# A message-passing kernel on one core: eight of 49 destination blocks take their neighbour sums from gathered rows in all three layers, not from a count panel

## The chip, the core and the metric

One core of one Trainium2 chip. Times are device microseconds (us) of one execution of the whole kernel; the figure compared is the median over runs. A profile is one further execution, taken by the hardware profiler. Engines: PE is TensorE (PEld its weight loads), DVE is VectorE, ACT is ScalarE, POOL is GpSimd, SP is SyncE, which here issues DMAs only.

## What is computed

A graph of 6250 nodes with 128 features and 106250 edges (two directions of 50000 random pairs and one self loop for each node), sorted by destination, and 32 attributes for each edge. Three layers of messages, then an attention layer over the same edges:

```python
for l in range(3):                      # L0: the part that the change touches
    m = concatenate([x[src], x[dst], edge_attr], axis=1)
    m = m @ Wm[l].T + bm[l]
    x = leaky_relu(segment_sum(m, dst), 0.01)
x = layernorm(x0 + leaky_relu(x, 0.01))
h = x @ W                               # L1: attention
e = leaky_relu((h @ att_src)[src] + (h @ att_dst)[dst], 0.2)
alpha = softmax of e over the edges of one dst
x = layernorm(x + segment_sum(alpha * h[src], dst) + bias)
```

The sum of messages is linear, so the kernel needs for each destination the sum of `x[src]` over its edges, its degree, and the sum of its edge attributes.

## The kernel before

The nodes are padded to 49 blocks of 128 (`NB`). Features are held as two f16 parts (high and low) whose products are added up in f32. The program is one list of instructions for each engine, in an order written out by hand; semaphores join them. It runs in these stages.

**Preparation (to about 77 us).** Sorts out where each block's edges begin (`first`), makes keys for the edges, and forms `zs`: for every source node the product of its features with the first layer's source weights, as high and low f16.

**Counting (77 to about 580 us), which is also layer 1.** One step for each destination block `o`. DVE makes one-hot matrices in four batches (`one_hots`, L670 and L672, in a ring of NV = 4 batches); PE multiplies them in 8 units of 4 matmuls (`count`, L746); ACT copies each unit from PSUM into `stage` (L795). That gives the block's count panel: 128 x 6272 counts, f16, how often each source feeds each destination. SP stores it to `counts` in HBM (1568 KB). PE, ten units (1.25 blocks) later, multiplies the panel with `zs` in 8 parts of 6 or 7 matmuls of 256 columns (`sums`, L760): the layer-1 sum of the block. Beside that, `ea_step` (L680, L685, L690, steps 0 to 4 of a block) adds up the block's edge attributes on DVE, from rows that POOL fetches with an indirect DMA (`eg`, a ring of two blocks, L640); `add_up` (L700, L704, L706) finishes block o - 2. POOL also fetches, once for each of 12 quads (L643), the source and destination of the edges of one block (`gpairs`, 19 tiles of 128 edges), for the attention. On DVE the order within one block is: batch 0, `ea_step` 0, batch 1, step 1, batch 2, step 2, `add_up` part 0, step 3, batch 3, step 4, `add_up` part 1. POOL's L640 for block o + 1 waits until DVE has done step 4 of block o - 1.

**Layers 2 and 3 (to 898 and to about 1245 us).** 13 groups: twelve of four blocks and one of one, in loops. SP reads the four panels in 7 pieces (`piece`, 896 KB each, `read`), one reader buffer for each piece. PE does 98 matmuls for each group, 49 source blocks by high and low, 14 for each piece, 512 columns wide (L1191, L1193), and between the pieces the node steps of the group before: `degrees` after piece 0, `linear` after piece 1, `turn_rows` after 3, and in layer 3 `turn_x1` after 5 and `h_rows` after 6. DVE (`node_steps`) and ACT (`take`) do the elementwise part of them. `linear` waits for `l_xd`, which DVE makes (L1027) as the first instruction of a group's node steps, after the last of the group before.

**Attention (1245 us to the end).** The same panels, in a quad scheme: quad q has blocks 4q to 4q + 2 from panels (`dense`), and block 4q + 3, of twelve quads, from gathered rows: POOL issues 19 indirect DMAs (L1651), each of 128 rows picked by `gpairs`, and PE multiplies them with one-hots of the edges' destinations. So the panel of a block 4j + 3 is read by layers 2 and 3 only.

## Time and profile before

| | us |
|---|---|
| median of 3 runs | 1780.01 (1779.45 to 1782.97) |
| the profiled execution | 1780.12 |
| its span, first to last instruction | 1778.4 |

| engine | busy us | share of the span |
|---|---|---|
| PE | 1619.3 | 91% |
| DVE | 1177.8 | 66% |
| ACT | 910.7 | 51% |
| POOL | 371.5 | 21% |

The time is that of a whole execution; the span leaves out 1.7 us around it. Busy shares are means over stages with different limits, so each stage is read by itself. Issuing a DMA counts as busy for POOL's indirect ones only. Matmuls overlap in the pipeline, so PE shows busy nearly all the time while any stream of them runs.

### The profile page before, as it was taken

What the parts mean: (1) busy time and instruction counts of PE and PEld (TensorE: products, weight loads), DVE (VectorE), ACT (ScalarE), POOL (GpSimd) and SP (SyncE); (2) the same over time, 40 slices, a digit from 0 to 9 for tenths busy, and PEclk for the clock granted to TensorE, in tenths of its full rate; (3) what the DMA queues carried; (4) which work ended last, traced back from release to release, by engine and by line L of the source; (5) the groups of instructions that cost most, each with busy time, mean ns of one, the idle gap of its engine ahead of it and who ended that gap; (6) DMA issues with size and microseconds to landing.
All of it is one profiled execution on the core that took longest, in us unless ns stands there. A gap on an engine that the chain in (4) does not pass through costs nothing. (4 is left out here: it accounts for less than half of the span.)

```text
span 1778.4 us, 31214 instructions
## 1 busy us (share of the span) xinstructions
PE 1619.3 (91%) x11427; PEld 1116.1 (63%) x11427; DVE 1177.8 (66%) x2419; ACT 910.7 (51%) x1787; POOL 371.5 (21%) x334
## 2 busy tenths in 40 slices
PE   5499999999999799999979999998189999999995
PEld 4377777777777344444444444444078888888884
DVE  7899999999998201100022333333689999999996
ACT  3377777777776300000021111111479888888885
POOL 6222201000010000000000000000027666665660
PEclk9689999999999899999989999999589999999998
DMA  3166565656655887888569888982587766766661
GB/s 132 55 222 246 216 246 212 241 223 229 236 219 216 290 274 252 256 272 252 172 230 297 282 272 272 285 270 78 189 245 230 228 206 213 223 215 209 200 200 51
DMA packets 193010, 393.58 MB, mean 221 GB/s; under 512 B 11593, under 2 KB 171927, under 8 KB 186224
## 3 DMA queue, kind: packets, MB, share of 16 engines
q1 hardware_dynamic: 140756, 306.33, 50.7%
q0 software_dynamic: 19424, 66.16, 12.2%
q10 hardware_dynamic: 32700, 19.37, 3.6%
q8 instruction: 80, 1.31, 0.3%
q14 instruction: 50, 0.41, 0.1%
HBM read 296.88 MB, written 94.92 MB: 220 GB/s over the span
## 5 line engine op out<-in xcount | busy, mean ns | idle before, releaser
L1191 PE MATMUL wide<-l_piece,l_x_hi 128*128 128x512 f16 (+1 forms) x1274 | 460.9, 369 | 7.6 <-DMA l_piece<-counts 7.6
L1193 PE MATMUL wide<-l_piece,l_x_lo 128*128 128x512 f16 (+1 forms) x1274 | 460.3, 369 | 0.0
L1651 POOL DMA_INDIRECT acc<-weighted_rows,edge_pairs x196 | 230.6, 1177 | 906.0 <-DMA weighted_rows<-att_wh 768.4
L1856 PE MATMUL bank<-att_wh,shared 128*128 128x258 f16 x2352 | 396.4, 274 | 0.0
L795 ACT CAST count_stage<-wide 128x784 f16<-128x784 f32 x392 | 318.1, 813 | 140.1 <-PE wide L746 138.1
L1856 PE MATMUL wide<-att_wh,shared 128*128 128x258 f16 x1274 | 336.3, 275 | 38.6 <-DVE shared L1730 33.9
L1913 ACT ACTIVATE att_steps<-feat,att_steep_src 128x384 bf16<-128x384 f32 (+1 forms) x637 | 325.8, 589 | 30.6 <-DVE shared L1730 30.1
L760 PE MATMUL bank<-zs,count_stage 128*128 128x256 f16 x2401 | 334.0, 273 | 0.0
L1856 PEld LDWEIGHTS bank<-att_wh,shared 128*128 128x128 f16 x2352 | 230.6, 98 | 31.2
L760 PEld LDWEIGHTS bank<-zs,count_stage 128*128 128x128 f16 x2401 | 230.9, 97 | 26.2
L746 PE MATMUL wide<-shared 128*128 128x196 f16 x1568 | 206.8, 254 | 31.3 <-DVE shared L672 23.4
L1191 PEld LDWEIGHTS wide<-l_piece,l_x_hi 128*128 128x128 f16 x1274 | 125.5, 99 | 149.0 <-issue 21.7
L1193 PEld LDWEIGHTS wide<-l_piece,l_x_lo 128*128 128x128 f16 x1274 | 125.6, 99 | 138.4 <-issue 10.5
L670 DVE TENSOR_TENSOR shared<-edge_keys,iota_pairs 128x1568 f16<-128x1568 f16 x196 | 188.7, 963 | 1.3 <-issue 1.3
L746 PEld LDWEIGHTS wide<-shared 128*128 128x128 f16 x1568 | 133.1, 99 | 84.5 <-DVE shared L672 79.0
L1027 DVE TENSOR_TENSOR l_xd<-feat,wide 128x512 f32<-128x512 f32 (+1 forms) x26 | 17.0, 654 | 221.3 <-PE wide L1135 221.3
L1856 PEld LDWEIGHTS wide<-att_wh,shared 128*128 128x128 f16 x1274 | 123.4, 98 | 62.9 <-issue 30.5
L1730 DVE TENSOR_TENSOR shared<-shared,att_steps 128x1536 f16<-128x1536 f16 (+3 forms) x182 | 148.4, 815 | 12.0 <-PE bank L1856 9.7
L1733 DVE TENSOR_TENSOR shared<-shared 128x1536 f16<-128x1536 f16 (+3 forms) x182 | 149.9, 823 | 6.3
L640 POOL DMA_INDIRECT count_eg<-in_ea,first_edge x49 | 48.8, 995 | 427.6 <-DVE count_eas L690 403.7
L672 DVE TENSOR_TENSOR shared<-edge_keys,iota_pairs 128x1024 f16<-128x1024 f16 x196 | 133.1, 679 | 0.0
L1030 DVE SCALAR_TENSOR_TENSOR l_y<-wide,feat 128x512 f32<-128x512 f32 (+1 forms) x26 | 17.2, 661 | 138.3 <-ACT feat L917 138.3
(250 smaller groups left out, 1507.7 us busy)
## 6 DMA issues: line engine op xcount, KB each, us to landing
l_piece<-counts SPq DMA_DIRECT2D x168, 896.0 KB, 4.9
counts<-count_stage SPq DMA_DIRECT2D x49, 1568.0 KB, 7.0
shared<-counts SPq DMA_DIRECT2D x84, 672.0 KB, 4.4
weighted_rows<-att_wh SPq DMA_DIRECT2D x7, 906.5 KB, 12.0
table_h<-l_hrow ACTq DMA_DIRECT2D x12, 264.0 KB, 3.7
l_piece<-counts SPq DMA_DIRECT2D x14, 224.0 KB, 2.5
acc<-weighted_rows,edge_pairs POOLq DMA_INDIRECT x196, 3.8
shared<-in_x ACTq DMA_DIRECT2D x12, 256.0 KB, 5.9
```

Source lines behind the costliest of these rows:

```text
L670: nc.vector.tensor_tensor(cols[:, v, :, :, :], key[:, 0, :, :].unsqueeze(2).to_broadcast([P, BG // 2, CW, 2]), iota2[:].unsqueeze(1).to_br ...
L672: nc.vector.tensor_tensor(lows[:, v, :, :, :], key[:, 1, :, :].unsqueeze(2).to_broadcast([P, BG // 2, P, 2]), iota2[:, 0:P, :].unsqueeze(1 ...
L746: mm = nc.tensor.matmul(wide[n % 2][:, g * 256:g * 256 + CW], lows[:, b % NV, m // 2, :, m % 2], cols[:, b % NV, m // 2, :, m % 2], start= ...
L760: mm = nc.tensor.matmul(got[:, 0:2 * D], stage[:, o % NS, b * P:(b + 1) * P], zs[:, b, :, :].rearrange("p k f -> p (k f)"), start=(b == 0) ...
L795: nc.scalar.copy(to[:, u, :, :, :], wide[n % 2][:].rearrange("p (g n) -> p g n", g=UG)[:, :, 0:CW].rearrange("p g (b w) -> p g b w", w=GW) ...
L1191: nc.tensor.matmul(bank[v][:, 0:n * P], x_hi[:, blk_h, :], moving, start=(blk_h == 0), stop=False)
L1193: mm = nc.tensor.matmul(bank[v][:, 0:n * P], x_lo[:, blk_h, :], moving, start=False, stop=(blk_h == NB - 1))
L1651: pool.indirect_dma_start(edge_row(i).bitcast(I32), None, wtab, bass.IndirectOffsetOnAxis(ap=gpairs[:, j, t, 0:1].bitcast(U32), axis=0)).t ...
L1730: nc.vector.tensor_tensor(pos, p_in, steps[:, s % NV, 0:n, 0:hn, :].rearrange("p s b n -> p s (b n)"), ALU.min).then_inc(pos_ready, 1)
L1733: nc.vector.tensor_tensor(masks[:, s % NV, 1, 0:n, 0:hn, :].rearrange("p s b n -> p s (b n)"), p_in, pos, ALU.subtract).then_inc(rest_read ...
L1856: mm = nc.tensor.matmul(bank[2 * (d + 1) + kind][:, 0:2 * HE], masks[:, s % NV, kind, d, h, :], wh[:, b, kind * 2 * HE:(kind + 1) * 2 * HE ...
L1913: st = nc.scalar.activation(steps[:, s % NV, 0:n, h, :], row_q, ACT.Relu, bias=steep_src[:, b:b + 1], scale=STEEP)
```

## The change

Blocks 4j + 3 of the eight quads j = 1, 2, 4, 5, 7, 8, 10, 11 (`LG`) get no count panel; the other 41 (`DENSE`) keep theirs. In what follows they are the gathered blocks.

- Preparation: SP also stores `zs` to a table in HBM, `ztab[0]`, one row of 512 bytes for each node (7 DMAs).
- Counting: for a gathered block there are no `one_hots` batches, no `count`, no ACT copies, no store. POOL issues 19 indirect DMAs of 128 rows from `ztab[0]`; DVE makes one one-hot (`edge_onehots`); PE does 19 matmuls of 256 columns in place of 49. The rows go to a ring in unused memory (`homes`, 18 rows). `gpairs` are fetched one quad ahead.
- Layers 2 and 3: the high and low parts move into one tile `x2`, which SP stores to `ztab[l]` between the reads of the first and the second group; groups are now the attention's quads (group q has block 4q - 1 and 4q to 4q + 2), all 13 written out. In the eight groups with a gathered block the streamed matmuls are 384 columns wide (128 in the last group), and after pieces 2 to 6 PE does the gathered block's 38 matmuls of 128 columns (`edge_sums`), with rows that POOL has fetched into `rows16` (one set of 19).
- The attention does the same as before; two of its semaphores are shared, so their targets are offset.

```diff
+    LG = [j for j in range(NJ) if j % 3]
+    DENSE = [o for o in range(NB) if (o + 1) % GQ or o // GQ not in LG]
+    EP = 4
+    NEP = -(-(GT + 1) // EP)
...
+                    for c in range(PC):
+                        sp.wait_ge(z_lo, min(NR, -(-(c + 1) * PH // 2)))
+                        sp.dma_start(ztab[0][c * PH * P:(c + 1) * PH * P, :].rearrange("(k p) f -> p k f", p=P),
+                                     zs[:, c * PH:(c + 1) * PH, :, :].rearrange("p k h f -> p k (h f)")).then_inc(ztab_out, 16)
...
+                homes = [a[:].bitcast(F16) for a in (src, dst)] + [shared[:, at:P * NCC - 2 * D].bitcast(F16)]
+                homes = [a[:, r * 2 * D:(r + 1) * 2 * D] for a in homes for r in range(a.shape[1] // (2 * D))]
...
-                        for o in range(NPAN):
+                        def attributes(o):
                             if o >= 2:
                                 pool.wait_ge(eas_ready, o - 1)
                             pool.indirect_dma_start(eg[:, o % 2, :, :].rearrange("p s f -> p (s f)"), None, ea,
...
+                        def edge_rows(g, i):
+                            ring = min(GT, len(homes))
+                            for t in range(i * EP, min(GT, (i + 1) * EP)):
+                                k = g * GT + t - ring
+                                if k >= 0:
+                                    pool.wait_ge(edges_used, k // GT * NEP + k % GT // EP + 1)
+                                pool.indirect_dma_start(edge_row(g, t), None, ztab[0],
...
+                        for o in range(NPAN):
+                            if o + 1 < NPAN:
+                                attributes(o + 1)
+                            j, i = o // GQ, o % GQ
+                            if i == 0 and j < NJ:
+                                pool.wait_ge(pairs_in, 16 * (j + 1))
+                            if i == 0 and j + 1 < NJ:
+                                edge_ends(j + 1)
+                            if j in LG:
+                                for part in ((0, 1), (2, 3), (), (4,))[i]:
+                                    edge_rows(LG.index(j), part)
...
+                        def one_hots(o, i):
+                            if o not in DENSE:
+                                if i == 1:
+                                    edge_onehots(o)
+                                return
...
+                                nc.tensor.matmul(got[:, 0:D], eaT[:, o * P:(o + 1) * P], w0es[:], start=False, stop=False)
+                            for t in tiles:
+                                mm = nc.tensor.matmul(got[:, 0:2 * D], edge_mask[:, t // 2, :, t % 2], edge_row(g, t),
+                                                      start=(t == 0), stop=(t == GT - 1))
...
+                            pool.wait_ge(ztab_out, 16 * PC * (l + 1))
+                            for g, j in enumerate(LG):
+                                n = l * len(LG) + g
+                                for t in range(GT):
+                                    if n:
+                                        pool.wait_ge(edges_used, NEP * (n - 1) + t // EP + 1)
+                                    pool.indirect_dma_start(rows16[:, t, :], None, ztab[l],
...
+                            read(0)
+                            for c in range(PC):
+                                sp.wait_ge(lo_ready, PC * fl + c + 1)
+                                sp.dma_start(ztab[l][c * PH * P:(c + 1) * PH * P, :].rearrange("(k p) f -> p k f", p=P),
+                                             x2[:, c * PH:(c + 1) * PH, :, :].rearrange("p k h f -> p k (h f)")).then_inc(ztab_out, 16)
+                            for q in range(1, NQA):
+                                read(q)
...
+                            for q in range(NQA + 1):
+                                if q < NQA and edges_of(q) is not None:
+                                    edge_onehots(q)
+                                if q:
+                                    node_steps(q - 1)
...
+                                for t in range(i * EP, last_t):
+                                    for half in range(2):
+                                        mm = nc.tensor.matmul(bank[7][:, v * P:(v + 1) * P], rows16[:, t, half * D:(half + 1) * D],
+                                                              edge_mask[:, t // 2, :, t % 2], start=(t == 0 and half == 0),
+                                                              stop=(t == GT - 1 and half == 1))
...
+                                    if edges_of(q) is not None and c >= PC - NEP:
+                                        edge_sums(q, c - (PC - NEP))
+                                    if q:
+                                        node_step(c, q - 1)
```

In `edge_rows`, `g` numbers the gathered blocks, `t` is the row tile and `i` the part of four tiles; with 18 homes for 19 rows, the last tile of a block waits for the first part of the same block's sums on PE. In `take`, a gathered block adds a second copy from PSUM for its 128 columns.

## Rows read from the trace of the kernel before

**Rows 1.** Busy time by stage: counting, layer 2, layer 3

```profile
120.00:560.00 440.00, 421.23 (x3739) 340.52 (x3737) 438.49 (x704) 329.88 (x573) 55.78 (x55) 1.00 0.61 230
...
591.00:898.00 307.00, 306.11 (x1391) 137.52 (x1392) 35.74 (x58) 32.15 (x42) 0.00 (x0) 0.99 0.79 254
...
910.00:1245.00 335.00, 328.37 (x1550) 157.89 (x1550) 107.90 (x454) 52.06 (x76) 0.00 (x0) 0.98 0.82 260
```

**Rows 2.** Timeline of DVE, one block of counting (start us, us)

```profile
279.65 0.96 DVE L670 TENSOR_TENSOR shared<-edge_keys,iota_pairs 128x1568 f16<-128x1568 f16 x1
280.54 0.68 DVE L672 TENSOR_TENSOR shared<-edge_keys,iota_pairs 128x1024 f16<-128x1024 f16 x1
281.14 1.52 DVE L680 TENSOR_TENSOR count_eg<-count_eg,slot_held 128x1320 f32<-128x1320 f32 x1
...
289.07 0.28 DVE L704 TENSOR_TENSOR shared<-shared,bank 128x128 f32<-128x128 f32 x1
289.38 0.36 DVE L706 SCALAR_TENSOR_TENSOR shared<-shared 128x128 f32<-128x128 f32 x1
289.67 0.96 DVE L670 TENSOR_TENSOR shared<-edge_keys,iota_pairs 128x1568 f16<-128x1568 f16 x1
```

**Rows 3.** Timeline of PE in that block: first part of the sums

```profile
284.57 0.82 PE L760 MATMUL bank<-zs,count_stage 128*128 128x256 f16 x6
```

**Rows 4.** Timeline of POOL in counting

```profile
109.16 0.94 POOL L640 DMA_INDIRECT count_eg<-in_ea,first_edge  x1 [8.00 <-DVE count_eas L690]
110.40 1.39 POOL L643 DMA_INDIRECT edge_pairs<-in_pairs,edge_at  x1 [0.30 <-issue]
```

**Rows 5.** Landing times: of the tile count_eg, and among the DMA issues

```profile
DMA to landing us min/median/max: 4.6/5.0/7.0
...
acc<-weighted_rows,edge_pairs POOLq DMA_INDIRECT x196, 3.8
```

**Rows 6.** POOL in the attention: timeline with DVE, and the group of all

```profile
1501.65 0.95 POOL L1651 DMA_INDIRECT acc<-weighted_rows,edge_pairs  x1 [0.30 <-issue]
...
1502.91 0.95 POOL L1651 DMA_INDIRECT shared<-weighted_rows,edge_pairs  x1 [0.30 <-issue]
...
1506.88 0.93 DVE L1730 TENSOR_TENSOR shared<-shared,att_steps 128x1536 f16<-128x1536 f16 x1
1507.00 1.62 POOL L1651 DMA_INDIRECT shared<-weighted_rows,edge_pairs  x1 [0.30 <-issue]
...
L1651 POOL DMA_INDIRECT acc<-weighted_rows,edge_pairs x196 | 230.6, 1177 | 906.0 <-DMA weighted_rows<-att_wh 768.4 <-PE wide L1877 82.4 <-issue 55.2
```

**Rows 7.** Timeline of PE in layer 2: 512 columns wide, then 128

```profile
639.72 0.38 PE L1191 MATMUL wide<-l_piece,l_x_hi 128*128 128x512 f16 x1
...
642.09 0.38 PE L1193 MATMUL wide<-l_piece,l_x_lo 128*128 128x512 f16 x1
...
889.07 0.22 PE L1191 MATMUL wide<-l_piece,l_x_hi 128*128 128x128 f16 x1
...
889.80 0.22 PE L1193 MATMUL wide<-l_piece,l_x_lo 128*128 128x128 f16 x1
```

**Rows 8.** Timeline of layer 3 around `linear`

```profile
989.95 0.39 PE L1135 MATMUL wide<-shared 1*128 x1
...
991.57 0.68 DVE L1027 TENSOR_TENSOR l_xd<-feat,wide 128x512 f32<-128x512 f32 x1
...
993.30 1.02 PE L1144 MATMUL wide<-l_sums,w 128*128 128x512 f32 x2
```

**Rows 9.** Start of layer 2: first matmul, and rate (windows)

```profile
591.84 0.59 PE L1191 MATMUL wide<-l_piece,l_x_hi 128*128 128x512 f16 x1 [3.75 <-DMA l_piece<-counts]
...
600.00:602.00 2.00, 2.00 (x11) 0.88 (x9) 0.00 (x0) 0.84 (x1) 0.00 (x0) 1.00 1.06 381
```

**Rows 10.** Windows behind counting, where PE stands idle

```profile
582.00:584.00 2.00, 0.00 (x0) 0.00 (x0) 0.00 (x0) 0.00 (x0) 0.00 (x0) 1.00 0.00 0
584.00:586.00 2.00, 0.00 (x0) 0.00 (x0) 0.00 (x0) 0.00 (x0) 0.00 (x0) 0.58 0.08 16
```

Columns of a windows row: stretch and its length in us; busy us and instructions of PE, PEld, DVE, ACT and POOL; granted TensorE clock as a share of full speed; mean DMA share; GB/s.

More of the change, by code:

```diff
@@ L77, in build @@
     assert NPAN % (2 * QP) == 1 and PC * PH == NB and CW <= 256 and GB == 32
+    ztab = [nc.dram_tensor(f"rows_hi_lo_{l}", [NP, 2 * D], F16).ap() for l in range(3)]
     counts = nc.dram_tensor("counts", [NPAN, P, NB * P], F16).ap()
@@ L137, in build @@
         G16 = 16 * C
+        ztab_out, edges_used, edge_hot = sem("rows_hi_lo_stored"), sem("edges_used"), sem("edge_onehot")
+        edge_got = [sem(f"edge_rows_got{i}") for i in range(NEP)]
         def chunk_of(eng, at):
@@ L933, in take @@
-                                act.dma_start(rows_of(table_h, q, n), hrow[:, 0:n, :]).then_inc(last_stored, 16)
-                            with act.Fori(0, (NQ - 1) // 2) as i:
-                                take(i * 2, 0, QP)
-                                take(i * 2 + 1, 1, QP)
-                            take(NQ - 1, 0, 1)
+                                act.dma_start(table_h[rows, :].rearrange("(k p) f -> p k f", p=P), hrow[:, a:z, :]).then_inc(last_stored, 16)
+                            for q in range(NQA):
+                                take(q)
@@ L1054, in node_steps @@
                                 dve.wait_ge(stat, NL * q + 1)
[L1055 to L1056 removed]
+                                for k in range(a, z):
                                     bn = nc.vector.bn_aggr(out=mv[:, k, :], in_=stats[:, k, :])
@@ new lines, in node_steps @@
+                                nc.vector.tensor_tensor(self_e[:, a:z], adst_t[:, a:z], hrow[:, a:z, D], ALU.add).then_inc(hc, 1)
+                                dve.wait_ge(hc, 3 * q + 3)
+                                nc.vector.tensor_reduce(largest[:, q:q + 1], acc[:, at], AX.X, ALU.max, apply_absolute_value=True)
+                                nc.vector.scalar_tensor_tensor(out=peak[:, blocks], in0=self_e[:, a:z], scalar=0.2,
+                                                               in1=self_e[:, a:z], op0=ALU.mult, op1=ALU.max)
@@ L1148, in turn_rows, with degrees @@
-                            def turn_rows(q, n):
-                                pe.wait_ge(y_ready, base_q + q + 2)
-                                pe.wait_ge(nodes_ready, base_q + q + 1)
-                                for k in range(n):
+                            def degrees(q):
+                                Q, (_, _, at, w) = base_q + q, of_quad(q)
+                                if Q:
+                                    pe.wait_ge(xd_ready, Q)
+                                else:
+                                    pe.wait_ge(deg_ready, 16)
+                                    pe.wait_ge(ones_made, 1)
+                                nc.tensor.matmul(bank[2][:, w], ones16, deg16[:, at], start=True, stop=True).then_inc(deg_ps, 1)
@@ new lines, in linear @@
+                            def linear(q):
+                                Q, (_, _, at, w) = base_q + q, of_quad(q)
+                                pe.wait_ge(taken, Q + 1)
+                                pe.wait_ge(xd_ready, Q + 1)
+                                if Q:
+                                    pe.wait_ge(y_ready, Q)
+                                nc.tensor.matmul(bank[3][:, w], w0[:, l, 0, :], sums[:, Q % 2, w], start=True, stop=False)
+                                nc.tensor.matmul(bank[3][:, w], w0e[:, l, :], eaT[:, at], start=False, stop=False)
+                                nc.tensor.matmul(bank[3][:, w], w0[:, l, 1, :], xd[:, w], start=False, stop=True).then_inc(y_ps, 1)
@@ L1195, in group @@
-                                    mm.then_inc(used, 1)
-                                    if before is not None:
-                                        node_step(c, *before)
-                            group(0, 0, QP, None)
-                            pe.wait_ge(deg_ready, 16)
-                            pe.wait_ge(ones_made, 1)
-                            with pe.Fori(0, (NQ - 3) // 2) as i:
-                                group(i * 2 + 1, 1, QP, (i * 2, 0, QP))
-                                group(i * 2 + 2, 0, QP, (i * 2 + 1, 1, QP))
@@ L1205, in _ @@
-                            group(NQ - 2, 1, QP, (NQ - 3, 0, QP))
-                            group(NQ - 1, 0, 1, (NQ - 2, 1, QP))
+                                        b = c * PH + h
+                                        for half in range(2):
+                                            mm = nc.tensor.matmul(bank[v][:, d0 * P:z * P], x2[:, b, half, :], piece[:, c, 0:z - d0, h * P:(h + 1) * P],
+                                                                  start=(b == 0 and half == 0), stop=(b == NB - 1 and half == 1))
```

378 lines of the change are left out of this document (217 added, 161 removed).

## The prediction, made before the change was run

> **What bounds the kernel now.** I read the busy time by windows first, then the timeline of one period of each stage, then the landing times. In counting, DVE is busy 438.5 of 440 us [rows 1]: it sets the pace, 10.02 us for each block (279.65 to 289.67 [rows 2]), and POOL is nearly idle. In layers 2 and 3 PE is the bound [rows 1]: it runs one matmul after another, with a pause at the start only [rows 9]. The attention does the same work after the change and I cost it at nothing. So the change is worth what it takes from DVE in counting and from PE in the layers, less what it gives to POOL, which in counting feeds DVE.
>
> **Counting, DVE.** A batch of one-hots costs 1.49 us (279.65 to 281.14 [rows 2]); four are 5.96, the rest of a block 4.06. A gathered block has one one-hot of 2560 elements instead: L670 has 1568 and holds DVE 0.89 us, L672 has 1024 and 0.60, so 0.60 + 1536 x 0.29 / 544 = 1.42. A small subtraction adds about 0.2. Steps that batches used to separate now follow each other: a link costs 0.03 us over the instruction's own time (289.07 to 289.38 for 0.28), while unlinked ones start 0.07 early, so 0.1 each, three of them. Sum 4.06 + 1.42 + 0.2 + 0.3 = 6.0: 4.0 us saved for each of eight blocks, 32 us, if DVE never waits. PE loses 32 count matmuls and 30 of the sums' 49 there, ACT eight copies; neither is the bound. The extra store in preparation ends beside other work.
>
> **Counting, POOL.** I take what the same kind of instruction shows in the attention. Issued while DVE runs nothing that blocks it, one takes 0.95 and the next starts 0.30 later: 1.26 from start to start (1501.65 to 1502.91 [rows 6]). Over 196 the mean is 1.177 plus 0.30, 1.48. The extra is a wait for DVE's f16 instruction that runs at the start: POOL's at 1507.00 takes 1.62, with L1730 busy to 1507.81 [rows 6]. In counting it looks the same: L640, issued beside f32 work, takes 0.94, L643, issued while L672 runs, 1.39 [rows 4]. An arrival at random among the one-hots, 5.96 us of each 10.02, waits 4 x (0.89² + 0.60²) / 2 / 10.02 = 0.23 on average, again 1.48. I take P = 1.48, with bounds 1.26 and 1.69 (each like L643). The Trainium skill (SBUF — State Buffer, "SBUF: two separate sides") calls the port pair of GpSimd and VectorE an exclusive lock for a whole instruction, which speaks against putting this work beside one-hots; the 1.62 and 1.39 of these rows agree with it.
>
> DVE needs the edge attributes of each block, and POOL's program fetches them between the row gathers. An attribute fetch costs POOL 1.24 and lands 5.0 after its start (4.6 to 7.0 [rows 5]); an edge-end fetch costs 1.69 [rows 4]. I follow the three kinds of quad; 4 blocks took 40.08 before.
>
> *B, the first gathered quad (j = 1, 4, 7, 10), from its first DVE block at 0.* POOL: attributes 1.24, edge ends 1.69, 8 rows, attributes 1.24, 8 rows, and only then the attributes of the gathered block: issued at 4.17 + 16P, landed at 9.17 + 16P = 32.85. DVE would want them at 30.06, as this block has no batch ahead of them. It ends 6.0 later: 15.17 + 16P = 38.85.
>
> *C, the quad after it.* The gathered block's 19th row waits for a home that its own first part of sums on PE frees. PE does that part behind the unit that needs the next block's second batch: 4.92 us into that block (284.57 against 279.65 [rows 2, 3]), done at 5.7. Behind that one row POOL holds the attributes of the block after next. So in C: row at 5.7, attributes at 5.7 + P, edge ends, 8 rows from 8.63 + P, attributes, 8 rows, the gathered block's attributes at 9.87 + 17P, landed at 14.87 + 17P, its end at 20.87 + 17P = 46.03. DVE's own work is 36.1. Here POOL is the bound, and DVE waits three times.
>
> *A, the quad without (j = 3, 6, 9).* Only the attributes behind the 19th row are late: 5.7 + P + 5.0 = 12.18 against 11.51, so 40.75.
>
> Three quads: 38.85 + 46.03 + 40.75 = 125.6 against 120.2, 5.4 us longer; four times is 21.6. The first quad has nothing before it (0.7) and the last no edge ends to fetch (1.7): counting gets 19.2 us slower, not 32 faster. PE stands idle some 6 us in DVE's longest wait. Its clock fell from 1.00 (2.4 GHz) through 0.58 to the lower level (1.2 GHz) within some 4 us of standing idle [rows 10], so it will fall there too. I add nothing: DVE is up to four batches ahead of PE, and PE's next block is light; at most 2 us each for four cycles.
>
> **Layers 2 and 3, PE.** Twelve matmuls of 512 columns start 2.37 us apart (11 steps, 0.2155 each), fourteen of 128 columns 0.73 apart (13 steps, 0.0562) [rows 7]. Eight blocks fewer: 8 x 98 x 0.0539 (a quarter of 0.2155) = 42.3 us off each layer. The gathered sums add 38 x 0.0562 = 2.14 for each block, 17.1 in all. The Trainium skill (TensorE: Matmul & The Clock Gate, "Back-to-back issue gap") has 81 ns for a matmul of 128 columns with its weight load; by that page it would be 38 x 0.081 = 3.1, and each layer about 7 us slower; the row has 56 ns.
>
> The start: SP now stores 3.2 MB of `x2` ahead of the second group's reads. At 381 GB/s [rows 9] 4.7 MB of the first group, 3.2 and the first piece of 0.9 take 23.1 us from about 587; PE is done with the first group at 591.84 + 98 x 0.1617 + some 2 for the lower clock = 609.7. That is 0.5 to 1.3 of waiting; I take 0.9. The tail: the last group's node steps have two blocks, 0.15 us more for each elementwise step (0.68 for 512 columns) and 0.25 for each of three f32 matmuls (1.02 for 512) [rows 8]: 1.6 in layer 2, 2.5 in layer 3's longer chain. The row gathers have about 22 us for 19 x 1.26 = 24, with a whole group's lead, so they are in time.
>
> Layer 3 has one wait more. `linear` starts at 993.30, and `l_xd` is ready at 991.57 + 0.68 = 992.25 [rows 8]: 1.05 in hand. With a gathered block two pieces ahead of it are 14 x 0.0539 = 0.75 shorter each, and `edge_onehots` (1.42) stands before L1027 on DVE, behind a tail that ends where L1027 starts now. PE waits 1.5 + 1.42 - 1.05 = 1.9 us; in seven groups 13.3. In the last group the chain of DVE and ACT is the bound, the edge matmuls hide, and the one-hot adds 1.4. Without that wait layer 3 would gain 13.3 more. In layer 2 DVE is idle, so its one-hot hides.
>
> Layer 2: -42.3 + 17.1 + 0.9 + 1.6 = -22.7. Layer 3: -42.3 + 15.0 (seven blocks) + 13.3 + 1.4 + 0.9 + 2.5 = -9.2. Together -31.9. Unrolling gets nothing: no gap of a loop shows in PE's row of busy time.
>
> **Sum.** 1780.1 (the profiled execution; the median of the runs is 0.1 less) + 19.2 - 31.9 = 1767.4, so 1767.
>
> **Rivals.**
> 1. *POOL is not in the way* (the fetches run far enough ahead): -32 - 31.9, 1716. For it: POOL is 21% busy over the span. Against it: its program order, and one quad of 19 rows at the smallest price is 24 of 36 us, in front of DVE's food. 7%.
> 2. *POOL is late, but not slowed by DVE*, P = 1.26: B is then DVE's 36.1, C 42.3, A 40.5: 118.9, 1.3 less than before; four times, and 2.1 for the ends: 7 faster in counting, 1741. 13%.
> 3. *Slower than before*: the attributes land later than 5.0, because they now start at any phase of the 1.57 MB stores and behind row gathers in one queue. Each us of it delays A, B and C by one: 12 us in all. From 6.1 the kernel is slower than before; at the largest landing seen, 7.0 [rows 5], 1767 + 24 = 1791. P = 1.69 gives 1796 by the same sums, with the crossing at 1.57. For it: the rows lie close. Against it: the stores get fewer where DVE waits, and rows land in 3.8 [rows 5]. 28%.
> 4. *No change* (both terms meet): 6%.
>
> The forecast itself, P near 1.48 and landing near 5.0, has 46%, with 1753 (no wait in layer 3) to 1776 as its own range. What 0.2% is, 3.6 us, is about what a measurement of this kernel can tell. Range: down to 1735, which leaves out rival 1, and up to 1797: faster 0.66, same 0.06, slower 0.28.
>
> **What would show it.** In counting: POOL busy most of quads B and C; DVE waiting for `count_eg` before L680 three times in C, longest (5 to 6 us) once; the stage some 19 us longer. POOL at 1.48 from issue to issue. Layer 2 about 23 us shorter, layer 3 about 9, with PE waiting some 2 us for `l_xd` before `linear`. Wrong if DVE shows no wait for `count_eg`, or if the row gathers of the layers hold PE.

## The result, and the profile after

The changed kernel takes 1816.73 us in the median (1810.65 to 1819.53, four runs), the kernel before 1780.36 on the same chip: the ratio is 1.0197, with a 95% interval of 1.0169 to 1.0226. It got slower by 2%; the forecast was 1767, with a range to 1797 and a chance of 0.28 for slower. The profiled execution took 1810.65, with a span of 1808.8 (before: 1780.1 and 1778.4). It is the fastest of the four: what follows explains 30 us of loss, and the 6 us from there to the median stand in no profile.

A ledger by stages comes first, because the total alone could hide two errors that cancel. The ledger compares one execution with one, and stages vary: in the seven runs with the same code for the layers, this one among them, layer 2 took 307.2 to 309.3 us and layer 3 364.6 to 369.9. Each border is the start of one instruction that both kernels have: DVE's first and last product of `count_eg` with `slot_held`, PE's transpose of `unit` that opens each layer, and SP's first store of `weighted_rows`.

| stretch, us | before | after | difference | predicted |
|---|---|---|---|---|
| start to first product | 82.32 | 83.09 | +0.8 | 0 |
| counting (first to last product) | 479.21 | 524.31 | +45.1 | +19.2 |
| passage to layer 2 | 25.24 | 23.64 | -1.6 | 0 |
| layer 2 | 318.93 | 309.28 | -9.7 | -22.7 |
| layer 3, to the first store | 370.42 | 365.07 | -5.3 | -9.2 |
| attention, to the end | 502.28 | 503.41 | +1.1 | 0 |
| span | 1778.4 | 1808.8 | +30.4 | -12.7 |

The three stages with a forecast moved the way that was forecast, and each came out slower than forecast; so the sign of the sum is the other one, +30.4 instead of -12.7. The windows of the profile after that answer to [rows 1] show where (stretch and length, then busy us and instructions of PE, PEld, DVE, ACT and POOL, granted clock, DMA share, GB/s):

```profile
120.00:560.00 440.00, 361.10 (x3019) 296.34 (x3018) 371.70 (x605) 257.09 (x469) 222.29 (x182) 0.91 0.57 207
640.00:925.00 285.00, 279.52 (x1655) 152.03 (x1654) 41.98 (x60) 28.18 (x44) 148.84 (x149) 0.99 0.83 267
965.00:1260.00 295.00, 279.50 (x1629) 154.68 (x1630) 105.53 (x431) 32.21 (x63) 150.10 (x152) 0.98 0.85 270
```

DVE, the bound of counting before, is now busy 371.70 of 440 us, and no other engine has taken its place: PE has 361.10, POOL 222.29. When no engine is full, look for a chain of dependent steps. The list of waits on DVE between 100 and 605 us (us in total, times, longest) says what it waits for:

```profile
DVE count_eg L751 <- DMA count_eg<-in_ea,first_edge: 77.8, 21, 8.3
```

It is the attribute fetch, as forecast. In DVE's timeline (start, us) through the first gathered quad, B, the next one, C, and the first block of A, these are the products that open a block's attribute work, with the stops ahead of them, and the two instructions that only a gathered block has:

```profile
142.32 1.53 DVE L751 TENSOR_TENSOR count_eg<-count_eg,slot_held 128x1320 f32<-128x1320 f32 x1
156.89 1.53 DVE L751 TENSOR_TENSOR count_eg<-count_eg,slot_held 128x1320 f32<-128x1320 f32 x1 [6.03 <-DMA count_eg<-in_ea,first_edge]
158.34 0.17 DVE L735 TENSOR_TENSOR edge_local<-edge_pairs,base 128x19 f16<-128x19 int32 x1
158.55 1.49 DVE L740 TENSOR_TENSOR shared<-edge_local,iota_pairs 128x2560 f16<-128x2560 f16 x1
164.22 1.53 DVE L751 TENSOR_TENSOR count_eg<-count_eg,slot_held 128x1320 f32<-128x1320 f32 x1
176.49 1.53 DVE L751 TENSOR_TENSOR count_eg<-count_eg,slot_held 128x1320 f32<-128x1320 f32 x1 [2.23 <-DMA count_eg<-in_ea,first_edge]
192.40 1.53 DVE L751 TENSOR_TENSOR count_eg<-count_eg,slot_held 128x1320 f32<-128x1320 f32 x1 [5.89 <-DMA count_eg<-in_ea,first_edge]
204.47 1.53 DVE L751 TENSOR_TENSOR count_eg<-count_eg,slot_held 128x1320 f32<-128x1320 f32 x1 [3.54 <-DMA count_eg<-in_ea,first_edge]
211.81 1.53 DVE L751 TENSOR_TENSOR count_eg<-count_eg,slot_held 128x1320 f32<-128x1320 f32 x1
```

In this first round the waits stand where the prediction put them: one ahead of B's gathered block (6.03), three in C (2.23, 5.89, 3.54), and one ahead of A's second block, at 223.89 (2.06). By the distances between the quads' first such products (B starts at 122.44, C at 164.22, A at 211.81, the next B at 253.93, and so on to the last product at 607.40) B takes 41.7 us (mean of four), C 47.9 (four) and A 42.1 (three), against 38.85, 46.03 and 40.75. A gathered block costs DVE about what was forecast: 156.89 to 162.73 (a batch of 1.49 stands ahead of 164.22) is 5.84, where 6.0 was worked out.

POOL's timeline shows what the fetches stand behind (start, us). First the second half of B, then C up to the second of its three late fetches:

```profile
136.52 1.33 POOL L665 DMA_INDIRECT count_eg<-in_ea,first_edge  x1 [0.30 <-issue]
138.15 0.94 POOL L678 DMA_INDIRECT dst<-rows_hi_lo,edge_pairs  x1 [0.30 <-issue]
139.40 1.45 POOL L678 DMA_INDIRECT dst<-rows_hi_lo,edge_pairs  x1 [0.30 <-issue]
141.16 1.46 POOL L678 DMA_INDIRECT dst<-rows_hi_lo,edge_pairs  x1 [0.30 <-issue]
142.92 1.74 POOL L678 DMA_INDIRECT dst<-rows_hi_lo,edge_pairs  x1 [0.31 <-issue]
...
151.10 0.94 POOL L665 DMA_INDIRECT count_eg<-in_ea,first_edge  x1 [0.30 <-issue]
...
169.53 1.19 POOL L678 DMA_INDIRECT src<-rows_hi_lo,edge_pairs  x1 [13.73 <-PE bank L835]
171.01 1.68 POOL L665 DMA_INDIRECT count_eg<-in_ea,first_edge  x1 [0.30 <-issue]
173.00 1.47 POOL L669 DMA_INDIRECT edge_pairs<-in_pairs,edge_at  x1 [0.30 <-issue]
174.77 0.94 POOL L678 DMA_INDIRECT src<-rows_hi_lo,edge_pairs  x1 [0.30 <-issue]
...
187.02 0.94 POOL L665 DMA_INDIRECT count_eg<-in_ea,first_edge  x1 [0.30 <-issue]
188.27 0.94 POOL L678 DMA_INDIRECT dst<-rows_hi_lo,edge_pairs  x1 [0.30 <-issue]
189.52 0.94 POOL L678 DMA_INDIRECT dst<-rows_hi_lo,edge_pairs  x1 [0.30 <-issue]
190.76 0.94 POOL L678 DMA_INDIRECT dst<-rows_hi_lo,edge_pairs  x1 [0.30 <-issue]
```

The fetch for the gathered block is issued at 151.10 and lands at 156.89, the moment DVE goes on. Eight rows from 138.15 to 151.10 are 1.62 each. The row at 169.53 is the 19th, which waited 13.73 us for PE; it carries the fetch at 171.01 with it. The rows at 188.27 to 190.76 fall into a stop of DVE (5.89 us, to 192.40) and take 0.94 each, as [rows 6] has it for POOL undisturbed. The whole of counting agrees: of the 151 row gathers on record between 100 and 605 us, 29 meet no DVE work and 12 meet DVE work other than one-hots, and all 41 take 0.94 to 0.95 us; the 110 that meet a one-hot take 1.33 in the mean and up to 2.38.

In layers 2 and 3 PE's timeline at the start of layer 2 answers to [rows 9], and SP's queue shows the order of transfers; the last two PE rows are the end of layer 2, and the last row of all is `linear` in layer 3, which answers to [rows 8]:

```profile
635.67 9.54 PE L1348 MATMUL wide<-l_piece,l_x_hi_lo 128*128 128x384 f16 x40 [3.30 <-DMA l_piece<-counts]
659.87 5.92 PE L1348 MATMUL wide<-l_piece,l_x_hi_lo 128*128 128x512 f16 x14 [5.24 <-DMA l_piece<-counts]
...
926.97 0.63 PE L1332 MATMUL bank<-shared 128*128 128x128 f16 x8 [1.07 <-DMA shared<-rows_hi_lo,edge_pairs]
930.69 0.52 PE L1332 MATMUL bank<-shared 128*128 128x128 f16 x6 [2.31 <-DMA shared<-rows_hi_lo,edge_pairs]
...
1025.90 1.10 PE L1279 MATMUL wide<-l_sums,w 128*128 128x512 f32 x2 [1.30 <-issue]
```

```profile
630.69 5.66 SPq L1090 DMA_DIRECT2D l_piece<-counts  x7
636.40 14.66 SPq L1096 DMA_DIRECT2D rows_hi_lo<-l_x_hi_lo  x7
651.10 18.98 SPq L1090 DMA_DIRECT2D l_piece<-counts  x9
```

The 3.30 us ahead of the very first matmul are no loss, as [rows 9] has 3.75 there. But PE waits 5.24 us for the first piece of the second group, whose read SP issued at 651.10, behind seven stores. SP's own waits for `x2` in these stores are 4.8 us in two:

```profile
SPq L1096 <- DVE l_x_hi_lo L1137: 4.8, 2, 3.6
```

Behind its wait PE works at the lower clock, as the third of these windows shows; the first two are for the stores and for the moment after them:

```profile
648.00:650.00 2.00, 2.00 (x14) 1.23 (x13) 0.00 (x0) 0.00 (x0) 0.00 (x0) 1.00 1.15 346
654.00:656.00 2.00, 0.63 (x4) 0.18 (x2) 0.00 (x0) 0.58 (x1) 0.27 (x1) 1.00 0.97 242
660.00:662.00 2.00, 2.00 (x6) 0.65 (x5) 0.00 (x0) 0.00 (x0) 1.39 (x3) 0.50 1.06 377
```

### The profile page after: what moved, and what is told of

The parts are those of the page before. It is cut to its first block and busy times, and to the rows that moved or that the text cites. A ratio compares the mean times of both kernels' runs of the same rounds, so it can differ in the third digit from the quotient of the medians.

```text
span 1808.8 us, 30319 instructions
## 1 busy us (share of the span) xinstructions
PE 1550.9 (86%) x11539; PEld 1130.2 (62%) x11539; DVE 1165.4 (64%) x2387; ACT 846.9 (47%) x1728; POOL 875.5 (48%) x790
## 5 line engine op out<-in xcount | busy, mean ns | idle before, releaser
L1348 PE MATMUL wide<-l_piece,l_x_hi_lo 128*128 128x384 f16 (+2 forms) x2548 | 469.9, 340 | 16.7 <-DMA l_piece<-counts 13.7
L997 POOL DMA_INDIRECT shared<-rows_hi_lo,edge_pairs x304 | 302.6, 995 | 344.0 <-PE bank L1332 181.9
L1348 PEld LDWEIGHTS wide<-l_piece,l_x_hi_lo 128*128 128x128 f16 x2548 | 241.7, 99 | 217.8 <-issue 44.5
L893 ACT CAST count_stage<-wide 128x784 f16<-128x784 f32 x328 | 265.1, 813 | 214.3 <-PE wide L818 209.9
L857 PE MATMUL bank<-zs,count_stage 128*128 128x256 f16 x2009 | 292.2, 287 | 0.3 <-PE bank L835 0.3
L818 PE MATMUL wide<-shared 128*128 128x196 f16 x1312 | 184.4, 268 | 102.0 <-DVE shared L728 98.5
L2010 PEld LDWEIGHTS bank<-att_wh,shared 128*128 128x128 f16 x2352 | 230.2, 98 | 30.7
L857 PEld LDWEIGHTS bank<-zs,count_stage 128*128 128x128 f16 x2009 | 204.4, 103 | 31.4 <-issue 0.7
L726 DVE TENSOR_TENSOR shared<-edge_keys,iota_pairs 128x1568 f16<-128x1568 f16 x164 | 158.9, 969 | 0.0
L751 DVE TENSOR_TENSOR count_eg<-count_eg,slot_held 128x1320 f32<-128x1320 f32 x49 | 74.9, 1529 | 79.4 <-DMA count_eg<-in_ea,first_edge 79.4
L678 POOL DMA_INDIRECT src<-rows_hi_lo,edge_pairs x54 | 66.6, 1233 | 87.4 <-PE bank L835 73.4
```

The costliest lines, as they stand in the source:

```text
L726: nc.vector.tensor_tensor(cols[:, v, :, :, :], key[:, 0, :, :].unsqueeze(2).to_broadcast([P, BG // 2, CW, 2]), iota2[:].unsqueeze(1).to_br ...
L818: mm = nc.tensor.matmul(wide[n % 2][:, g * 256:g * 256 + CW], lows[:, b % NV, m // 2, :, m % 2], cols[:, b % NV, m // 2, :, m % 2], start= ...
L857: mm = nc.tensor.matmul(got[:, 0:2 * D], stage[:, d % NS, b * P:(b + 1) * P], zs[:, b, :, :].rearrange("p k f -> p (k f)"), start=(b == 0) ...
L893: nc.scalar.copy(to[:, u, :, :, :], wide[u % 2][:].rearrange("p (g n) -> p g n", g=UG)[:, :, 0:CW].rearrange("p g (b w) -> p g b w", w=GW) ...
L997: pool.indirect_dma_start(rows16[:, t, :], None, ztab[l], bass.IndirectOffsetOnAxis(ap=gpairs[:, j, t, 0:1].bitcast(U32), axis=0)).then_in ...
L1348: mm = nc.tensor.matmul(bank[v][:, d0 * P:z * P], x2[:, b, half, :], piece[:, c, 0:z - d0, h * P:(h + 1) * P], start=(b == 0 and half == 0 ...
```

## The experiments

Theory 1: DVE starves because the attribute fetches stand in POOL's program behind the row gathers and behind the 19th row's wait. Two rivals: TensorE, with its clock down to 0.80 between 160 and 200 us, sets the pace (theory 2); or the transfers are in each other's way and everything lands late, whatever the order (theory 3).

**Half the rows.** From the second gathered block on, `edge_rows` leaves out the odd tiles, and the targets of the waits are lowered to match.

```diff
                                 k = g * GT + t - ring
+                                if g and t % 2:
+                                    continue
```

> From the second gathered block on, counting fetches only the ten even row tiles of 19 (the nine odd ones use rows left from an earlier block, so the sums of these blocks are others). Theory 1 (the attribute fetches stand behind row gathers in POOL's order): the attributes of a gathered block are issued some 12.9 us earlier and are there in time, so quads B fall from 41.8 to about 36.5; the 19th row and the attributes behind it are as late as before, so C is about 38.5 and A 42. Three quads 117 instead of 131.7; the first B quad stays at 41.8: about 53 us less in all, near 1760. Theory 2 (TensorE, whose granted clock falls to 0.80 in these quads, sets the pace): its work is the same, so counting stays within 5 us, near 1812. Theory 3 (transfers in each other's way make the attributes land late, whatever the order): half the rows, half the loss, some 20 to 25 us less, near 1790.

Measured: 1761.16 (1757.67 to 1761.62), ratio 0.9882 (0.9866 to 0.9899). The first gathered quad, still with all 19 rows, took 42.0 us, about what the changed kernel has; the later B quads took 35.9, C 39.0 to 40.2, A 41.5 to 42.0. Half the rows give back the whole stop ahead of B's gathered block and not half of it, as theory 3 would have it, and A, where the 19th row decides, stays as it was. PE does the same matmuls in these quads, and in the second B quad its granted clock is back at 1.00:

```profile
245.00:281.00 36.00, 34.93 (x310) 28.56 (x311) 35.76 (x59) 23.80 (x45) 14.54 (x13) 1.00 0.71 267
```

DVE is busy 35.76 of 36 us: with PE's work unchanged, it is DVE that sets the pace again, and the clock is full where DVE does not stop. Theory 2 falls.

**One more home.** The 19th row no longer waits for a home that its own block's sums free.

```diff
-                homes = [a[:, r * 2 * D:(r + 1) * 2 * D] for a in homes for r in range(a.shape[1] // (2 * D))]
+                homes = [a[:, r * 2 * D:(r + 1) * 2 * D] for a in homes for r in range(a.shape[1] // (2 * D))] + [ring("home", [P, 2 * D], F16)[:]]
```

> One more home for a gathered row, so the 19th row waits for nothing; order and number of fetches as in the changed kernel. Theory 1 (POOL's order): the attributes behind the 19th row are in time, quad A falls from 42.1 to about 40.1, C from 47.6 to about 42, B stays at 41.8: three quads 124 instead of 131.7, about 31 us less, near 1785. Theory 2 (TensorE's clock sets the pace): no change beyond 5 us. Theory 3 (transfers in each other's way): no change beyond 5 us, as the same bytes move.

Measured: 1794.27 (1790.92 to 1796.14), ratio 1.0068 (1.0051 to 1.0085), 22 us less than the changed kernel. A is 40.0 to 40.1 and B 41.7 to 42.0, as theory 1 has them, but C is 44.9 to 45.5 and not 42. DVE's and POOL's rows in C say why:

```profile
164.24 1.38 POOL L669 DMA_INDIRECT edge_pairs<-in_pairs,edge_at  x1 [0.31 <-issue]
170.99 2.20 POOL L678 DMA_INDIRECT src<-rows_hi_lo,edge_pairs  x1 [5.37 <-PE bank L835]
...
185.20 0.94 POOL L665 DMA_INDIRECT count_eg<-in_ea,first_edge  x1 [0.31 <-issue]
```

```profile
174.66 1.53 DVE L751 TENSOR_TENSOR count_eg<-count_eg,slot_held 128x1320 f32<-128x1320 f32 x1
192.85 1.53 DVE L751 TENSOR_TENSOR count_eg<-count_eg,slot_held 128x1320 f32<-128x1320 f32 x1 [8.17 <-DMA count_eg<-in_ea,first_edge]
```

The wait for PE went one row further: with 19 homes it is the next gathered block's first row that needs one back, and it holds POOL for 5.37 us. My expectation forgot that. And the fetch behind those rows landed in 7.65 us (185.20 to 192.85). Bytes and row count are the changed kernel's, so theory 3's "no change" fails, and theory 2's with it.

**Another order**, with 19 homes and then with 18. The rows go out 5, 5, 5 and 4 in the quad's four blocks, each time behind that block's attribute fetch; `edge_rows` takes tiles `i * 5` to `i * 5 + 4`.

```diff
-                                for part in ((0, 1), (2, 3), (), (4,))[i]:
-                                    edge_rows(LG.index(j), part)
+                                edge_rows(LG.index(j), i)
```

> 19 homes, and the 19 rows of a gathered block issued 5, 5, 5 and 4 in the four blocks of the quad instead of 8, 8, none and 3; the same fetches otherwise. Theory 1 (POOL's order): POOL needs 1.24 + 5 x 1.6 = 9.2 us for a block of 10.02, the attributes are issued ahead of the rows and land some 3 us before DVE wants them; quads of both kinds with a gathered block take 36.1 to 37, the others 40.1, three quads about 113 instead of 131.7: counting gets some 70 us shorter than in the changed kernel and some 27 shorter than before, near 1740. Theory 2 (TensorE's clock): the clock comes back only if DVE's waits go, so the gain would stay below 10 us. Theory 3 (transfers in each other's way): within 10 us of the changed kernel, near 1810.

> The rows issued 5, 5, 5 and 4 in the four blocks of the quad, but with the changed kernel's 18 homes. Theory 1 with two separate parts (the order and the missing home): the first gathered quad is as with 19 homes, 37.8 us; the quad without gathered blocks is 42.1 as in the changed kernel, since its second block's attributes stand behind the 19th row; the second gathered quad, where that wait comes ahead of five more rows, some 43: three quads 123 us, about 1780. Rival (the order alone is what counts): as with 19 homes, 1754.

Measured: 1754.12 (1752.25 to 1754.42) with 19 homes, ratio 0.9849 (0.9833 to 0.9866); 1763.98 (1761.53 to 1765.78) with 18, ratio 0.9911 (0.9894 to 0.9927). The order alone gives back 53 us, the home alone 22, both 63. The same fetches of the same bytes, and a kernel 1.5% faster than before instead of 2% slower: theory 1 holds. DVE's waits for attributes in counting, first with 19 homes and then with 18:

```profile
DVE count_eg L750 <- DMA count_eg<-in_ea,first_edge: 20.6, 11, 3.4
```

```profile
DVE count_eg L750 <- DMA count_eg<-in_ea,first_edge: 31.5, 21, 3.5
```

Two sizes were off. With 19 homes I had hoped for about 1740; quads B took 37.8 to 38.4 us and C 38.2 to 39.6, where nearly all of DVE's waits stand ahead of the block behind a gathered one (1.4 to 3.4 us): a POOL step of 1.24 + 5 x 1.6 is longer than a gathered block's 5.84. With 18 homes I had A at 42.1, C at 43 and 1780 in all; A is 40.0 to 40.4 and C 41.3 to 41.9. The 19th row still waits there, and POOL's timeline has it so, where the quad's first batch starts at about 198.9:

```profile
204.68 1.17 POOL L678 DMA_INDIRECT src<-rows_hi_lo,edge_pairs  x1 [3.51 <-PE bank L834]
206.15 0.94 POOL L665 DMA_INDIRECT count_eg<-in_ea,first_edge  x1 [0.30 <-issue]
```

The release comes 5.8 us into the block, as in the changed kernel's A (216.12 against 210.32), but there the same two instructions took 2.18 and 1.68 us. With 1.17 and 0.94 the fetch is issued 1.0 us earlier in the block, and it was there 4.3 us later (DVE's product at 210.46) instead of 5.29 (218.60 to 223.89): the time behind the release, issue and landing, decides whether this wait costs anything.

**Rows over eight blocks.** Where a gathered block has none in the quad before, POOL starts its rows there: 2, 2, 3, 3, 3, 2, 2 and 2; the other gathered blocks take 4, 5, 5 and 5. 19 homes.

```diff
+                            first = GQ * j if after else GQ * (j - 1)
+                            for o in range(first, GQ * j + GQ):
...
-                            if j in LG:
-                                for part in ((0, 1), (2, 3), (), (4,))[i]:
-                                    edge_rows(LG.index(j), part)
+                            edge_rows(o)
```

> 19 homes, and the rows of a gathered block with none before it are issued 2 or 3 at a time over eight blocks (from the quad before), those of the second gathered block in a row 4, 5, 5 and 5 in its own quad. Theory 1 (POOL's order): the first gathered quad goes at DVE's pace, 36.0 us, the second about 37.5 (POOL is full there), the third 40.05: three quads 113.6 us against 116.5 with 5, 5, 5 and 4; about 1742. Rival (what is left of the waits comes from slow landings, not from a full POOL): as with 5, 5, 5 and 4, about 1754.

Measured: 1745.05 (1743.6 to 1749.93), ratio 0.9799 (0.9783 to 0.9815). B is 36.0 in all four, DVE's own pace, and no stop is left in it. C is 38.2 to 40.9 where 37.5 was expected, one A quad took 41.1, and DVE's waits are down to 14.5 us in eight. How much of what is left is POOL's full program and how much slow landings is not shown.

**The layers alone.** `DENSE` is all 49 blocks, counting gathers nothing (the targets of the waits on the shared semaphores are shifted to match), layers 2 and 3 are those of the changed kernel.

```diff
-    DENSE = [o for o in range(NB) if (o + 1) % GQ or o // GQ not in LG]
+    DENSE = list(range(NB))
...
-                            if j in LG:
-                                for part in ((0, 1), (2, 3), (), (4,))[i]:
-                                    edge_rows(LG.index(j), part)
```

> Counting makes all 49 panels as the kernel before does and gathers no rows (the first layer's table of rows is still stored); layers 2 and 3 are those of the changed kernel, with the gathered blocks. The stages add up, by all theories: -1.6 at the passage to layer 2, -9.7 and -5.3 in the layers, +1.1 in the attention and +0.8 ahead: about 1765, 15 below the kernel before. If the layers' part depended on what counting leaves behind (a lower clock, a late POOL), it would be lower still, near 1755.

Measured: 1768.19 (1765.1 to 1770.36), ratio 0.9922 (0.9905 to 0.9938). The layers' change alone is worth 12.6 us, and counting takes 479.9 us, as before (479.2): nothing of its loss comes from the layers.

**The stores of `x2` behind the reads.**

```diff
                             def read(q):
...
                                 for c in range(PC):
+                                    if q == 1 and c:
+                                        keep(c - 1)
...
-                            read(0)
-                            for c in range(PC):
-                                sp.wait_ge(lo_ready, PC * fl + c + 1)
...
+                            for q in range(NQA):
                                 read(q)
+                                if q == 1:
+                                    keep(PC - 1)
```

> The seven stores of x2 into the row table go out one behind each piece read of the second group, instead of all seven ahead of it; the same bytes, counting as in the changed kernel. Theory A (the stores stand ahead of the second group's reads in SP's order and TensorE waits for them, 3.3 and 5.2 us, and its clock falls meanwhile): each of layers 2 and 3 starts some 8 us sooner, 16 in all: about 1800. Rival (the reads and stores together are more than the transfers can carry in that time, in any order): the waits move to later pieces and no more than 5 us are gained in all, 1812 or above.

Measured: 1806.45 (1802.31 to 1813.34), ratio 1.0159 (1.0137 to 1.0182), 10 us less than the changed kernel, between the two expectations. The first `degrees` of layer 2 stands at 665.72 in the changed kernel and at 657.37 here:

```profile
665.72 0.33 PE L1270 MATMUL wide<-shared 1*128 1x384 f16 x1
```

```profile
657.37 0.33 PE L1274 MATMUL wide<-shared 1*128 1x384 f16 x1
```

From the layer's opening transpose (631.04 and 631.18) to it is now 26.2 us in layer 2 and 25.5 in layer 3, where the changed kernel has 34.7 and 33.0: 8.5 and 7.5 less, all that theory A said, with the same bytes moved, and no wait of PE for `l_piece` is left in either. Part comes back behind it: in layer 2 one group takes 26.18 instead of 21.95 (between starts of `degrees`), and PE's waits for gathered rows in that layer's stretch are

```profile
PE bank L1336 <- DMA shared<-rows_hi_lo,edge_pairs: 5.7, 4, 2.4
```

instead of 3.4 us in two. The row gathers need all seven stores, so later stores make later rows.

**The one-hot behind `xd`.** In `node_steps` the call of `edge_onehots(q + 1)` follows the product `xd`.

```diff
                                 nc.vector.tensor_tensor(xd[:, w], feat[:, at], bank[2][:, w], ALU.mult).then_inc(xd_ready, 1)
+                                if q + 1 < NQA and edges_of(q + 1) is not None:
+                                    edge_onehots(q + 1)
...
-                                if q < NQA and edges_of(q) is not None:
-                                    edge_onehots(q)
```

> In layers 2 and 3 the one-hot of a gathered block is issued on VectorE behind the product xd of the group before it instead of ahead of it; all else as in the changed kernel. Theory B (the one-hot makes xd, and so `linear` on TensorE, late by about 1.5 us in eight groups of layer 3): some 10 us less, about 1806, and TensorE's wait ahead of `linear` gone from those groups. Rival (that wait comes from the shorter pieces ahead of `linear` alone): it stays at about 1 us in each of them, and no more than 4 us are gained.

Measured: 1799.34 (1792.08 to 1800.91), ratio 1.0109 (1.0093 to 1.0126). By the ledger of the profiled execution (1792.08, the fastest of four) layer 3 is 13.5 us shorter and layer 2 2.2; another 4.8 are in counting, which the edit does not touch. PE's waits ahead of `linear` between 975 and 1240 us, first in the changed kernel and then here:

```profile
PE wide L1279 <- issue: 8.3, 7, 1.3
```

```profile
PE wide L1279 <- issue: 2.9, 1, 2.9
```

Three groups of layer 3 went from 25.62, 25.56 and 24.88 us (between starts of `degrees`) to 24.22, 25.55 and 23.49: 1.4 in each of two, near the one-hot's own 1.49. The seven waits are gone; the one that is left lay behind this stretch before. The seven groups with a gathered block ahead of the last give 9.1 us together, by their distances. Another 3.9 us are in the last group, 18.4 instead of 22.3.

**All of it.** The eight-block order, the stores behind the reads, the one-hots behind `xd`.

> The last schedule of counting, with the stores of x2 behind the second group's reads and the one-hots behind xd. If the causes are separate their gains add: 1742 less 16 less 10, about 1716. If the layers' reads and stores are limited by what the transfers carry, or the wait ahead of `linear` stays, it is near 1735.

Measured: 1723.06 (1721.5 to 1723.61), ratio 0.9676 (0.966 to 0.9692): 3.2% faster than the kernel before, with the same eight blocks gathered. By the ledger against before: counting -19.1, passage -1.7, layer 2 -15.6, layer 3 -22.1, attention +1.3. The three gains of the single runs would add up to 1717; the 6 us that are missing show in part in layer 2, where two groups take 23.3 and 25.6 us instead of 21.95 and 22.7, behind the later stores.

**Seven gathered blocks.** The same with the last one, j = 11, back in the dense path.

```diff
-    LG = [j for j in range(NJ) if j % 3]
+    LG = [j for j in range(NJ) if j % 3 and j < NJ - 1]
```

> The kernel with the rows over eight blocks, the stores behind the reads and the one-hots behind xd (1723), with seven gathered blocks instead of eight: the last quad (j = 11) gets its panel. Theory (each gathered block pays): counting loses 4 us less the attributes' wait in that quad, layer 2 loses 3.0 and wins back 2 to 3 us of waiting for its last rows, layer 3 loses 3 and wins back 1.4: some 5 us more, 1728. Rival (the last one costs more than it saves, as its rows are late in both layers): below 1723.

Measured: 1720.34 (1716.59 to 1724.69), ratio 0.9655 (0.9639 to 0.9671). The intervals meet, so it is no slower and not shown to be faster. I had expected 1728, from a gain for each gathered block; the last one, whose rows layer 2 waits for at its end, shows none here.

## Why the prediction missed

**What held.** The bounds of the layers, the cost of a gathered block on DVE (5.84 against 6.0), the place of the five waits for `count_eg` (one in B, three in C, one in A), the split of quads into three kinds, that a chain through POOL would take DVE's place as the bound of counting, and that counting would get slower and the layers faster. Also the price of gathered sums: three groups of layer 2, two of them with a gathered block, take 68.9 us between starts of `degrees` against 74.9, so a gathered block saves 3.0, where 42.3 / 8 - 2.14 = 3.15 was forecast. The Trainium skill (TensorE: Matmul & The Clock Gate, "Back-to-back issue gap") has 81 ns for one such matmul in a stream with its weight loads; by it the saving would be 2.2, an estimate. The measured 3.0 agrees with the 56 ns of [rows 7].

**The term of counting that was mis-sized: the chain through POOL.** The chain was the right one and its price was wrong: counting got 45.1 us slower, not 19.2. B starts, at its first batch, at 120.95. The fetch that matters was to land at 32.85 from there and landed at 35.94: 2.15 us more for sixteen rows (1.61 each instead of 1.48), 0.39 for the attribute fetch among them (1.63 instead of 1.24), 0.79 for the landing (5.79 instead of 5.0), and 0.24 less at the start (first row at 123.64). C lost 1.1 in the 19th row's release (6.8 instead of 5.7), 0.75 in the fetch behind it and got some back where DVE stood still; it came out 1.6 longer in its first instance and 1.9 in the mean. A lost 1.0 in the row that was released (2.48 to the next start instead of 1.48) and 0.3 in the landing. Four times 2.9, four times 1.9 and three times 1.4 are 23.4, and 2.5 are in the first quad (0.8 longer than before) and in the last C, which was to be 1.7 shorter for want of an edge-end fetch and is not: the 25.9 us between +19.2 and +45.1.

I had averaged P over an arrival at random. But POOL's issues and DVE's batches repeat with the block, so an arrival isn't random: in B, the durations 1.45, 1.46, 1.74, 1.18, 1.34, 0.95 follow each other from issue to issue in both halves. Over the 151 row gathers between 100 and 605 us the mean is 1.23 + 0.30 = 1.53; in B, where they are on the path, it is 1.61. Rival 3 named both, a longer P and a later landing, and priced each alone, 1791 to 1796. Here each moved by part of that, and together they are the 25.9 us. Alone, they would have given 1767.4 + 25.9 = 1793, inside the range; the 16.9 us of the layers, which no rival had, took the kernel out of it.

That the lengthening comes with DVE's one-hots is read from the rows: none in the 41 gathers that meet no one-hot, up to 1.44 us in the 110 that do, and a mean of 1.00 over the 304 gathers of layers 2 and 3, where DVE has one one-hot in a group. The Trainium skill (SBUF — State Buffer, "SBUF: two separate sides") has the port pair of the two engines as an exclusive lock for a whole instruction; the rows fit that. No run here takes the one-hots of counting away.

**The step of the layers that failed: the start.** I had PE wait 0.9 us for the second group, from bytes and 381 GB/s. It waited 5.24 and then ran at the lower clock. A sum of bytes says when they can all be there if each read is issued in time and the rate holds. Neither was so: SP's reads of the second group left from 651.10 on, behind the seven stores, two of which waited for `x2`, and the transfers carried 346 GB/s at 648 to 650 us and 242 at 654 to 656, not 381. (The sum itself has 4.7 MB for the first group; three panels of 128 x 6272 f16 are 4.8, which is 0.3 us.) In layer 2 that was 8.4 us (34.7 measured to the first `degrees`; 26.3 forecast, the 30.7 of before less 4.4), and the run with the stores behind the reads, which moves the same bytes, gave back 8.5: it is the order of SP's program that costs this. Another 3.4 us are the waits for the last gathered block's rows (1.07 and 2.31), which I had called in time; the prediction's own sign of being wrong, row gathers that hold PE, is there. And 1.2 are eight times 3.0 instead of 3.15: together the 13 us between -22.7 and -9.7.

**Layer 3.** The start was off here too: 33.0 us to the first `degrees`, where the before's 31.6 less 4.4 are 27.2, so 5.8 too little. That the one-hot ahead of `xd` makes PE wait is shown by the run that moves it. But its sizes were off: PE's waits ahead of `linear` were 8.3 us in seven, not 13.3; moving the one-hot gave back 9.1 in seven groups, 4.2 less than forecast, and 3.9 in the last group, where 1.4 was forecast, 2.5 too little. 5.8 - 4.2 + 2.5 is 4.1, against the 3.9 us between -9.2 and -5.3; each is from single executions, whose layer 3 varies by more than what is left. That the forecast's 13.3 and 1.4 add up to nearly the 13.5 that the move gave is luck: one is too long and the other too short.

**Small ones.** The passage to layer 2 (-1.6), the attention (+1.1) and the start (+0.8) I had at nothing.

## What to carry to other kernels

When work moves to a queue that also feeds the bound engine, the queue's order can count for more than its load: POOL was half busy, and the same fetches made counting 45 us longer or 19 shorter depending on which stood ahead of which (counting in the changed kernel and with the rows over eight blocks: 524.3 and 460.2 us, before 479.2). Issue what the bound engine needs next ahead of the bulk, and give a buffer enough slots that the bulk never waits inside that queue. And for the range, reckon with every stage missing to the same side at once: here neither counting's miss (25.9 us) nor the layers' (16.9) would have left it alone.

## What the runs showed of the hardware

- A row gather (128 rows of 512 bytes) holds POOL 0.94 to 0.95 us where no one-hot of DVE meets it (41 of 151 in counting) and 1.33 in the mean, up to 2.38, where one does (110), with 0.30 us between any two.
- The fetch into `count_eg` lands 4.6 to 7.0 us after its issue before [rows 5]. In the run that gathers no rows in counting it is 4.4 to 7.5, and once, at 91 us, 11.1; with row gathers in the same queue 4.4 to 10.3 (half the rows) and 4.2 to 9.5 (5, 5, 5 and 4, 19 homes), of the 24 landings of 49 that these two traces hold. The medians are 5.0, 5.0, 5.1 and 5.6.
- Behind a stop of 5.24 us PE's granted clock was 0.50 (660 to 662 us), the lower of its two levels, and taking the stop away gave back 8.5 us. In counting the clock was 0.80 in a stretch where DVE stopped (160 to 200 us) and 1.00 in the B quad without a stop (245 to 281 us of the run with half the rows).
